# A graph attention layer on 8 cores: the own context rows' dots moved to TensorE, the first chunk in whole words, the tail by blocks and pairs

**Profiler page.** The page is one execution under the profiler, slowest core; times in us unless marked ns, Lnnn a source line. Parts: engine busy times, 40 slices in busy tenths (PEclk is TensorE's granted clock), DMA queues, the critical chain, the costliest instruction groups (busy, mean ns, idle before and its releaser), DMA issues.

```text
span 210.2 us, 4319 instructions; the slowest of 8 cores (207.9 to 210.2 us)
## 1 busy us (share of the span) xinstructions
PE 182.8 (87%) x1576; PEld 154.5 (74%) x1576; DVE 177.7 (85%) x478; ACT 121.9 (58%) x216; POOL 8.2 (4%) x28
## 2 busy tenths in 40 slices
PE   0677489899999999999999999999699989977960
PEld 0324378788888888888788888788588878854850
DVE  2089999999989798998989897986998798987881
ACT  2047489476575566657483939483848457570551
POOL 2000000000000000000000000000000000000561
PEclk9999999999999999999999999999999999996998
DMA  5999999999999999999999999999999999500032
GB/s 82 281 345 313 372 310 343 329 362 326 334 345 338 337 348 329 301 332 327 346 335 357 317 340 343 355 323 357 336 352 325 299 337 344 203 3 0 25 106 83
DMA packets 10681, 60.63 MB, mean 288 GB/s; under 512 B 1312, under 2 KB 2336, under 8 KB 4512
## 3 DMA queue, kind: packets, MB, share of 16 engines
q1 hardware_dynamic: 10656, 60.30, 85.9%
HBM read 59.25 MB, written 1.05 MB: 287 GB/s over the span
## 4 chain that ended last, share of the span: by engine, by line
DMA 52%; PE 23%; DVE 12%; SPq 5%; issue 3%; ACT 2%; POOL 1%; POOLq 0%; DVEq 0%
DMA adjacency_words<-in_adj 23%; DMA context_ring<-in_ctx 15%; DMA x_ring<-in_x 14%; PE accumulators L357 8%; PE accumulators L361 7%; PE accumulators L358 7%; DVE adjacency_words L648 4%; DVE dot_products L586 3%; SPq L226 2%; DVE x_pairs L640 2%; SPq L240 2%; DVE adjacency_words L679 1%; ACT adjacency_words L466 1%; SPq L235 1%; ACT squares L494 1%
## 5 line engine op out<-in xcount | busy, mean ns | idle before, releaser
L357 PE MATMUL accumulators<-x_pairs,adjacency_words 128*128 128x257 f16 x512 | 118.6, 274 | 10.9 <-DVE adjacency_words L648 7.0
L358 PE MATMUL accumulators<-x_pairs,adjacency_words 128*128 128x257 f16 x512 | 118.6, 275 | 0.0
L648 DVE SCALAR_TENSOR_TENSOR adjacency_words<-row_words,column_words,adjacency_words 128x1024 f32<-128x1024 f32 x60 | 75.6, 1280 | 8.7 <-ACT adjacency_words L466 8.5
L361 PE MATMUL accumulators<-x_pairs,adjacency_words 128*128 128x257 f16 x512 | 72.7, 274 | 0.0
L466 ACT ACTIVATE adjacency_words<-adjacency_words 128x2048 f32<-128x2048 f32 x30 | 57.2, 1906 | 20.1 <-DMA adjacency_words<-in_adj 19.9
L357 PEld LDWEIGHTS accumulators<-x_pairs,adjacency_words 128*128 128x128 f16 x512 | 50.3, 98 | 21.0 <-issue 12.8
L361 PEld LDWEIGHTS accumulators<-x_pairs,adjacency_words 128*128 128x128 f16 x512 | 50.4, 98 | 6.5
L358 PEld LDWEIGHTS accumulators<-x_pairs,adjacency_words 128*128 128x128 f16 x512 | 50.3, 98 | 6.3
L586 DVE SCALAR_TENSOR_TENSOR dot_products<-context_ring,v_right 128x512 f32<-128x512 f32 x64 | 40.5, 685 | 3.3 <-DMA context_ring<-in_ctx 3.2
L494 ACT ACTIVATE squares<-x_ring 128x512 f32<-128x512 f32 x28 | 17.4, 624 | 30.6 <-DMA x_ring<-in_x 30.6
L640 DVE SCALAR_TENSOR_TENSOR x_pairs<-x_ring,x_factors_scaled,x_pairs 128x256 f16<-128x256 f32 x56 | 24.5, 477 | 0.0
(11 more groups left out here) (67 smaller groups left out, 81.7 us busy)
## 6 DMA issues: line engine op xcount, KB each, us to landing
adjacency_words<-in_adj SPq DMA_DIRECT2D x32, 1024.0 KB, 30.2
context_ring<-in_ctx SPq DMA_DIRECT2D x16, 1024.0 KB, 30.7
x_ring<-in_x SPq DMA_DIRECT2D x14, 512.0 KB, 29.8
own_x<-in_x SPq DMA_DIRECT2D x2, 512.0 KB, 14.3
out_rows<-rows_out SPq DMA_DIRECT2D x8, 128.0 KB, 2.5
w_common_rows<-in_w_common SPq DMA_DIRECT2D x1, 512.0 KB, 5.8
eight_vectors_and_biases<-in_w_small SPq DMA_DIRECT2D x1, 3.0 KB, 1.7
```

Of the source, the lines that this page charges most:

```text
L357: nc.tensor.matmul(ps[:, g, 0:D + 1], hi, X[:, 0, 0:D + 1], start=first, stop=False)
L358: nc.tensor.matmul(ps[:, g, 0:D + 1], lo, X[:, 0, 0:D + 1], start=False, stop=False)
L361: return nc.tensor.matmul(ps[:, g, 0:D + 1], hi, X[:, 1, 0:D + 1], start=False, stop=last)
L648: nc.vector.scalar_tensor_tensor(out=w, in0=arow[:, :], scalar=t[:, jb:jb + 1], in1=w, op0=ALU.max, op1=ALU.min).then_inc(s_word, 1)
```

**Old kernel.**

- time, median of 3 runs: 211.87 us (211.21 to 212.54)
- profiled execution: time, span of its slowest core: 212.22 us, 210.2 us
- busy share of PE, DVE, ACT, POOL: 87%, 85%, 58%, 4%
- HBM read: 59.25 MB
- DMA busy, slices 2 to 34 of 40: 9 tenths or more, 281 to 372 GB/s
- an adjacency piece, issue to landing: 30.2 us (median)
- w_common landed; first context chunk landed: 7.0 us; 10.8 us
- first matmul of a block: 19.2 us
- 8 matmuls of 128x257 back to back: 0.88 us
- word instruction 128x1024 on DVE; x low part; dot of 128x512: 1280 ns; 477 ns; 685 ns

**Reference program.**

```python
# x (8192, 256), adj (8192, 8192) of zeros and ones, context (8192, 512), W_common (256, 512)
in_fts = context @ W_common.T
left = in_fts @ w_left + b_left            # = context @ (W_common.T @ w_left) + b_left
right = in_fts @ w_right + b_right
logits = left[:, None] + right[None, :]
logits = jnp.where(logits >= 0, logits, 0.2 * logits)
logits = jnp.where(adj <= 0.0, -jnp.inf, logits)
coefs = jax.nn.softmax(logits, axis=-1)
return _layernorm(x + relu(coefs @ x), axis=-1)
```

**Patch.**

- The host lays the two own context chunks out transposed (the 512 inputs in 4 blocks on the partitions, the rows along the free axis). TensorE computes v as columns (8 float32 matmuls with 2 columns), VectorE copies them out, and each own chunk's dots with both v vectors are 16 float32 matmuls with 2 columns. They replace 8 left and 8 right dots on VectorE. The right v, repeated on all partitions, is still made (2 matmuls instead of 4) for the other 14 chunks.
- Both own context chunks are loaded first, then x of chunk 0, then adjacency piece 0, as two transfers.
- The row words of all 8 groups are made before the first block; the first chunk's blocks run like all others, in instructions of 1,024 columns, with all 8 groups. The half words are gone. Eight warm-up matmuls ahead of the row words become four.
- Order in a chunk on VectorE: three of the four word instructions now come ahead of the next chunk's dots.
- Tail: the last piece is two transfers, and the masks of the last four blocks are four ScalarE instructions of 128x1024 rather than two of 128x2048. Blocks 60 and 61 are multiplied for groups 0 to 5 ahead of the walk by groups; groups 6 and 7 take all four blocks in the walk (before, all groups did, and group 7 two more).
- The finish runs in batches (0,1), (2,3), (4,5), (6), (7) for reciprocal, residual, root and shift; all quotients are on ScalarE. The reduction of the bounds, before the finish until now, is put in two parts behind batches 2 and 3.

```diff
+    TAIL = 6
+    BATCHES = ((0, 1), (2, 3), (4, 5), (6,), (7,))
...
             sp.dma_start(W[:, :, :], w_common.rearrange("(p h) k -> p h k", p=P)).then_inc(s_w, 16)
-            load_context(0)
+            for c in range(OWN):
+                load_context(c)
             load_x(0)
-            load_piece(0)
-            load_context(1)
-            load_piece(1)
-            load_x(1)
-            for c in range(1, NCH):
+            for c in range(NCH):
                 for a in range(c * PPC, (c + 1) * PPC):
                     load_piece(a)
+                if OWN <= c + 1 < NCH:
+                    load_context(c + 1)
                 if c + 1 < NCH:
-                    load_context(c + 1)
                     load_x(c + 1)
...
+            def own_dots(c):
+                pe.wait_ge(s_ctx[c], 16)
+                for s in range(CB):
+                    for k in range(KC):
+                        m = nc.tensor.matmul(pdot[c][:, s, :], cring[:, c, k, s * P:(s + 1) * P], vcol[:, k, :],
+                                             start=(k == 0), stop=(k == KC - 1))
+                m.then_inc(s_own, 1)
+
+            pe.wait_ge(s_wc, 16)
             pe.wait_ge(s_w, 16)
-            for c in range(2):
-                pe.wait_ge(s_wrep, c + 1)
+            for k in range(KC):
                 for h in range(HB):
-                    m = nc.tensor.matmul(ps[:, 6 + c, 0:CIN], wrep[:, c, h, :], W[:, h, :], start=(h == 0),
+                    m = nc.tensor.matmul(pcol[:, k, :], W[:, h, k * P:(k + 1) * P], wcol[:, :, h], start=(h == 0),
                                          stop=(h == HB - 1))
-                m.then_inc(s_v, 1)
+            m.then_inc(s_v, 1)
+            pe.wait_ge(s_wrep, 1)
+            for h in range(HB):
+                m = nc.tensor.matmul(ps[:, 7, 0:CIN], wrep[:, h, :], W[:, h, :], start=(h == 0), stop=(h == HB - 1))
+            m.then_inc(s_vrep, 1)
+            pe.wait_ge(s_vcol, 1)
+            own_dots(0)
+            pe.wait_ge(s_warm, 1)
+            warm_up(FILL // 2)
+            own_dots(1)
...
             repeat_rows(0)
+            repeat_rows(1)
             warm_up(FILL)
...
-            for jb in range(CB, JB - CB):
+            for jb in range(JB - CB):
                 x_high_ready(jb)
                 pe.wait_ge(s_word, jb + 1)
-                block(jb, range(G if jb < JB - CB - LAG else G - 1)).then_inc(s_mm, 1)
-
+                block(jb, range(G)).then_inc(s_mm, 1)
+
+            for jb in range(JB - CB, JB - PB):
+                x_high_ready(jb)
+                pe.wait_ge(s_word, jb + 1)
+                block(jb, range(TAIL))
             for g in range(G):
-                for jb in range(JB - CB - (LAG if g == G - 1 else 0), JB):
+                for jb in range(JB - PB if g < TAIL else JB - CB, JB):
                     x_high_ready(jb)
                     pe.wait_ge(s_word, jb + 1)
                     m = block(jb, [g], last=(jb == JB - 1))
...
+            def own_right(c):
+                cols = slice(c * CB, (c + 1) * CB)
+                dve.wait_ge(s_own, c + 1)
+                nc.vector.tensor_copy(r[:, cols], pdot[c][:, :, 1]).then_inc(s_dot, CB)
...
             dve.wait_ge(s_v, 1)
-            left_dots(0)
+            nc.vector.tensor_copy(vcol[:, :, :], pcol).then_inc(s_vcol, 1)
             left_terms(0)
-            dve.wait_ge(s_vr, 1)
-            right_dots(0, range(2))
+            own_right(0)
+            clip(0)
             row_words(0)
-            right_dots(0, range(2, CB))
-            clip(0)
+            left_terms(1)
             row_words_high(0)
-            pack(0)
...
             row_words(1)
-            right_dots(1, range(CB - 1))
+            own_right(1)
+            clip(1)
+            within_bounds(0)
+            row_words_high(1)
             dve.wait_ge(s_arow, 4)
-            half_words(1, 0)
-            half_words(1, 1)
-            right_dots(1, range(CB - 1, CB))
-            clip(1)
-            half_words(1, 2)
-            half_words(1, 3)
-            for c in range(1, NCH):
+            for c in range(NCH):
                 pack(c)
                 words(c * CB)
                 low(c, (0, 1))
                 words(c * CB + 1)
                 low(c, (2, 3))
-                if c + 1 < NCH:
+                words(c * CB + 2)
+                if OWN <= c + 1 < NCH:
                     right_dots(c + 1)
                     clip(c + 1)
-                words(c * CB + 2)
+                if c + 1 < NCH:
+                    within_bounds(c + 1)
                 words(c * CB + 3)
...
+            def finish(turn, unscale=None):
+                reciprocal(turn, 0)
+                for k in range(NB):
+                    residual(turn, k, unscale)
+                    if k + 1 < NB:
+                        reciprocal(turn, k + 1)
+                    moments(turn, k)
+                    if k >= 1:
+                        shift(turn, k - 1)
+                    if turn == 0 and k == NB - 3:
+                        bounds_by_row()
+                    if turn == 0 and k == NB - 2:
+                        bounds()
+                dve.wait_ge(s_rstd, turn * NB + NB)
                 nc.vector.tensor_scalar(y[:, G - 1, :], y[:, G - 1, :], st[:, G - 1, 7:8], st[:, G - 1, 10:11],
                                         ALU.subtract, ALU.mult).then_inc(s_last, 1)
```

More of the change, by code:

```diff
@@ L49, in build @@
     GB = G // 2
+    KC = CIN // P
     OWN = G // CB
@@ L56, in build @@
     NXH = 4
-    LAG = 2
     FILL = 8
+    TAIL = 6
+    BATCHES = ((0, 1), (2, 3), (4, 5), (6,), (7,))
+    NB = len(BATCHES)
+    BATCH_OF = {g: k for k, batch in enumerate(BATCHES) for g in batch}
     BANK = 512
@@ L169, in build @@
         s_keep = sem("masks_ready")
-        s_half = sem("first_words_of_first_groups_ready")
+        s_keepl = sem("last_masks_ready")
+        s_adjl = [sem(f"last_adjacency_in{k}") for k in range(PB)]
+        s_adj0 = sem("first_adjacency_block_in")
         s_word = sem("words_ready")
@@ L239, in load_piece @@
                     sp.wait_ge(s_mm, PB * (a - NAB + 1))
+                if a == 0:
+                    sp.dma_start(ring[:, 0, 0, :], adj[0][:, 0, :]).then_inc(s_adj0, 16)
+                    sp.dma_start(ring[:, 0, 1, :], adj[0][:, 1, :]).then_inc(s_adj[0], 16)
+                    return
+                if a == NP - 1:
+                    for s in range(PB):
+                        sp.dma_start(ring[:, a % NAB, s, :], adj[a][:, s, :]).then_inc(s_adjl[s], 16)
+                    return
                 sp.dma_start(ring[:, a % NAB, :, :], adj[a]).then_inc(s_adj[a % NAB], 16)
@@ L304, in _, with roots @@
                                     pattern=[[-1, P]], channel_multiplier=1).then_inc(s_id, 1)
[L306 to L311, removed]
+            def roots(turn, k):
+                g, e = BATCHES[k][0], BATCHES[k][-1] + 1
+                pool.wait_ge(s_mv, turn * G + e)
+                nc.gpsimd.tensor_scalar(st[:, g:e, 9], st[:, g:e, 8], EPS, None, ALU.add).then_inc(s_ve, 1)
+                pool.wait_ge(s_ve, turn * NB + k + 1)
+                nc.gpsimd.tensor_tensor(st[:, g:e, 10], st[:, g:e, 9], power[:, 0:e - g], ALU.pow).then_inc(s_rstd, 1)
             pool.wait_ge(s_const, 6)
-            for g in range(G):
-                roots(g)
+            for k in range(NB):
+                roots(0, k)
             pool.wait_ge(s_flag, 1)
@@ L319, in _ @@
             with pool.If(general != 0):
-                for g in range(G):
-                    roots(G + g)
+                for k in range(NB):
+                    roots(1, k)
         @block.tensor
@@ L386, in x_high_ready @@
                 pe.wait_ge(s_fhi, jb // CB + 1)
[L389 to L398, removed]
             pe.wait_ge(s_arow, 4)
-            for jb in range(CB):
-                pe.wait_ge(s_word, jb + 1)
-                block(jb, range(GB, G)).then_inc(s_mm, 1)
-            for jb in range(CB, JB - CB):
+            pe.wait_ge(s_dot, OWN * CB)
+            pe.wait_ge(s_vr, 1)
+            for jb in range(JB - CB):
                 x_high_ready(jb)
                 pe.wait_ge(s_word, jb + 1)
-                block(jb, range(G if jb < JB - CB - LAG else G - 1)).then_inc(s_mm, 1)
+                block(jb, range(G)).then_inc(s_mm, 1)
[3 more added lines that the diff above has]
+                block(jb, range(TAIL))
             for g in range(G):
-                for jb in range(JB - CB - (LAG if g == G - 1 else 0), JB):
+                for jb in range(JB - PB if g < TAIL else JB - CB, JB):
                     x_high_ready(jb)
@@ L495, in squares, with quotient, normalise, finish @@
                                          accum_out=SS[:, n:n + 1]).then_inc(s_sq, 1)
[L497 to L504, removed]
+            def quotient(turn, g):
+                act.wait_ge(s_rd, turn * NB + BATCH_OF[g] + 1)
```

(92 more changed lines are left out.)

160 lines of the change are left out of this document (55 added, 105 removed).

**Outcome.** New time over old: 1.0177, so slower.

The changed kernel takes 216.1 us (median of 10 runs) against 212.44 us before (10 runs); the ratio is 1.0177, 95% interval 1.0152 to 1.0203. It is slower by 1.8%. The profiled execution took 216.72 us, with a span of 214.7 us on its slowest core (before: 212.22 and 210.2 us). Executions in which the cores of one die take longer at a lower clock, such as one of 243.75 us among these ten, count in the medians but not in the ratios.

What follows compares the result with a forecast made beforehand. The DMA queue was taken to bound the middle, VectorE's finish the tail. The last normalisation at about 204.3 instead of 206.23 us gains 1.9 us of 211.87, giving 209.9 us, range 207.9 to 212.0.

Steps and rivals of the forecast that it cites:

- That the transfers bound the middle and end at the same time: Middle: the DMA queue bounds the kernel at some 335 GB/s; no byte moves, so the stream still ends at 180 to 185 us.
- The size of the new head: Head: 24 plus 16 float32 matmuls at one weight load each, some 5 us more for row words; first block at 24 to 27 us.
- The clock in the head: Head: each new float32 matmul was priced at a weight load of 0.19 to 0.34 us, with no clock named.
- Up to about 28 us it costs nothing: Head: TensorE, at 10.6 us a chunk against 10.9 for transfers, makes good a first block as late as about 28 us.
- The tail: Tail: TensorE ends near 197 instead of 203 us, but VectorE follows late; last normalisation at about 204.3 instead of 206.23 us.
- The terms named for that stretch: Finish on VectorE from 191.8 us: about 1 us first quotients, 8.9 us pair work, 2.4 us bounds, then the root on GpSimd.
- The rival named in the prediction: Head: float32 matmuls cost some 0.4 us, blocks begin at 31 us, TensorE reaches the tail 3 us late; 212.9 us, no own chance.

**Why the prediction was wrong.**

The prediction was 209.9 us, 1% faster, in a range of 207.9 to 212.0 us. Measured were 216.1 us against 212.44 us, a ratio of 1.0177 (1.0152 to 1.0203).

**The main cause of the measured outcome**, and of the 6.2 us between it and the prediction, is that the first block of the chunk loop starts at 30.5 to 35.3 us instead of 18 to 19.5 us. From the first to the last matmul of the blocks TensorE needs 168.85 us without a gap. To be done at 198 us, when the last words and the shortened walk allow it, it would have to begin by 29 us. It begins later, never waits again, and ends at 204.2 us in the slowest core, 6.2 us later than the 198.0 us that it reaches with the new tail behind the old head. With three quarters of the own dots' matmuls left out and nothing else changed, the first blocks came at 21.0 to 24.6 us and the kernel took 209.92 us, a ratio of 0.987 (0.9822 to 0.9918). A second sign of it: the changed kernel took 216.1 us where the kernel before took 212.44 us, and 216.59 us on a chip where that one, bound by its transfers, took 214.92 us; the loss there was 1.0% (ratio 1.0096).

Against the kernel before, the last normalisation comes 4.6 us later in the slowest core: 1.3 us because TensorE ends later (204.18 against 202.90 us), and 3.3 us because more of the finish lies behind its last matmul (6.64 against 3.33 us). That second part is a loss only behind a late TensorE: with the old tail and finish put back behind the new head the kernel took 213.24 us, a ratio of 1.0037, and with the new tail and finish behind the old head 210.45 us.

**That the transfers bound the middle and end at the same time: half right.** The stream did end between 180 and 185 us in both profiles. But it bounds the kernel only while TensorE is ahead of it, and this is what the change took away.

**The size of the new head: the step that failed.** The prediction priced each of the 40 two-column float32 matmuls at one weight load of 0.19 to 0.34 us and put the first block at 24 to 27 us. In the profile each of them is two matmul instructions with a weight load each, 0.213 us apart at the slow clock: 80 instructions and 17.0 us instead of 7.6 to 13.6 us. The sum also doesn't name the two wide float32 matmuls that stay (3.6 us in core 1, from 10.70 to 14.25 us) and the four warm-ups (1.7 us, from 20.94 to 22.60 us). The way to the first block in core 1 is 7.3 us for W_common, 16.8 us of two-column instructions, 5.2 us of wide float32 matmuls and warm-ups, and 6.0 us from there to the first block: 35.3 us. The page of before shows the doubling already: the group of line 334 says x8 where the program has four matmuls. By the Trainium skill, FP8 and Floating Point Precision, section TensorE Precision Notes, a true FP32 matmul makes four passes through the array. The trace agrees: two matmuls of 512 columns are four instructions, and in core 1 of the changed kernel the weight loads behind the first two, with that of the next matmul, start 0.85 us apart (11.70, 12.55, 13.40 us), that is two passes of 512 columns at 1.2 GHz for each instruction.

**The clock in the head: not seen.** The prediction used weight loads of 0.19 and 0.34 us as bounds of a range, and didn't ask at which clock the new instructions would run. This matters as much as the doubling: at the 0.115 us an instruction that a run with the fast clock showed (16 in 1.84 us), 80 take an estimated 9.2 us, inside the prediction's 7.6 to 13.6 us. With 14 wide warm-up matmuls ahead of them the head's first 16 two-column instructions took 1.84 us instead of 3.54 us, the first blocks came at 27.1 to 29.5 us, and the kernel took 212.26 us against 216.59 us for the changed kernel on the same chip. In the own dots of the first chunk, or in the four warm-ups right behind them, the granted clock still went to 0.50, with TensorE busy all the time. In the changed kernel three of the eight cores of the profiled run had the slow pace for all 64 own-dot instructions (6.83 us for a chunk) and five had it for the second chunk only (3.7 to 4.1 us for the first); the time is that of the slowest core. The Trainium skill, TensorE: Matmul & The Clock Gate, section "What's actually happening", has the throttled state as the default that activity releases. The rows agree in part: with the warm-ups ahead, the first 16 instructions had the fast pace. But the granted clock then fell although TensorE had not paused.

**"Up to about 28 us it costs nothing": borne out.** With three quarters of the own dots left out and first blocks at 21.0 to 24.6 us, TensorE waited for words again and the kernel gained 1.3% over before. With the 14 warm-ups and first blocks at 27.1 to 29.5 us it gained 1.2% over before on its chip (0.9878), hardly less. No run has a first block at 28 us in every core.

**The tail: right, under a condition that failed.** The prediction had TensorE end near 197 us, the last normalisation at about 204.3 us, and 209.9 us. With only the tail changed, the last matmul came at 197.98 us, the last normalisation at 204.65 us, and the time was 210.45 us, a ratio of 0.9899 (0.9855 to 0.9943). Part of that closeness is luck: the first reciprocal came at 193.01 us instead of 191.8 us, and from there to the last normalisation it took 11.64 us instead of 12.5 us. The terms named for that stretch (1 us, 8.9 us and 2.4 us) also leave only 0.2 us for the root, where the row of before has VectorE wait 0.95 us for GpSimd. It also had VectorE, with the bounds inside the finish, hide most of TensorE's gain: TensorE ended 5 us earlier, the finish 1.6 us. The condition is a TensorE that ends early. Multiplying blocks 60 and 61 ahead of the walk pays where TensorE has idle time to do it in. With none, the likely reading is that it only makes the walk shorter, so that more of the finish falls behind the last matmul: 6.64 us instead of 3.33 us. Moving the bounds back ahead of the finish, into 9.4 us in which VectorE was idle, took it to 4.90 us and the time to 214.88 us, a ratio of 1.0106 (1.0059 to 1.0152); the remaining 1.6 us were not taken apart. The parts don't add up: the head alone is 1.0037 (1.0018 to 1.0057), the tail alone 0.9899, and both together 1.0177.

**The rival named in the prediction was nearly the case.** It had float32 matmuls of 0.4 us, blocks from 31 us, and 212.9 us. The matmul took 0.43 us. Its rule, that each us by which TensorE ends late is one us of time, held: TensorE ended 6.2 us later than with the new tail alone, and the time was 6.2 us above the forecast. The rival's time was too low only because it had TensorE 3 us late, with blocks from 31 us, where the slow cores begin at 34 to 35 us.

Left open: why some cores reach the full clock during the wide float32 matmuls and others don't; and whether the bounds' place is worth anything once the head is short (0.9857 with it on one chip, 0.987 without it on another, intervals overlapping).

**What to carry to other kernels.**

Before moving work to an engine, find in the page how many instructions one such operation of the program is there, and price it at the slower clock that the rows show: here 16 dots of 0.69 us each on VectorE became 64 instructions and 13.4 us on TensorE. Ask how late the bounding chain may start: the busy time of the next engine, without gaps, counted back from the end (here 168.85 us from 198 us) says how much of a delay is free. A tail that does work early pays only where the engine is idle early, so time the tail alone and the head alone; the two can be -1.0% and +0.4% and give +1.8% together.

**What the runs showed of the hardware.**

- A two-column float32 matmul of a 128x128 weight is two instructions, 0.213 us apart at the slow clock (32 in 6.83 us) and 0.11 to 0.12 us apart at the fast one (16 in 1.84 us, with the warm-ups ahead of them).
- With 14 warm-ups ahead, the granted clock fell from 1.00 to 0.50 in every core, during an unbroken row of 32 such instructions or in the four matmuls of 512 columns right behind it, and stayed there for the 6.83 us of the next row. TensorE did not pause in between.
- The clock column of the windows isn't always the pace: in core 1 of the changed kernel it says 1.00 throughout the head, where four warm-ups of 512 columns took 1.87 us. In the kernel before eight of them took 1.89 us. The four took 1.87 us also where the column says 0.50, in the run with the 14 warm-ups. So the pace of a known instruction is the better witness here, and it is the likely reason why the slower cores show the higher mean clock.
